# Cross attention and a mixture of experts: the second layer's bias moved from a TensorE product to VectorE

## What was changed

`b2` is no longer multiplied on PE. It is loaded as eight more rows of `rows`, turned with the other vectors at the start, and kept as columns of `cols` (`b2_col`). For the first 13 steps the score multiplication becomes (y + bias column) x score row in one DVE instruction, which for expert 0 writes the running sum directly. For the last three experts of batch 1, whose score goes into the hidden rows, three new DVE instructions (`add_bias`) add score row x bias column to the running sum: two ahead of the scaling of step 13, one ahead of that of step 15. The two PE products, the two ACT copies and their semaphores are gone. The reload of a spread row now waits for the addition of batch 0's expert (`acc_v`), not for its multiplication.

```diff
-        rows = sb("rows", [E * HC + 4, P])
-        cols = sb("cols", [P, E * HC + 4])
+        rows = sb("rows", [E * HC + 4 + E, P])
+        cols = sb("cols", [P, E * HC + 4 + E])
...
+        def b2_col(e):
+            return cols[:, E * HC + 4 + e:E * HC + 5 + e]
...
+            sp.dma_start(rows[E * HC + 4:, :], b2).then_inc(rows_loaded, 16)
...
-            sp.dma_start(b2_sb[:, :], b2).then_inc(tail_loaded, 16)
...
-                        sp.wait_ge(y_scaled, e + 1)
+                        sp.wait_ge(acc_v, e + 1)
...
-            def bias_term(b):
-                pe.wait_ge(score_copied, b + 1)
-                if not b:
-                    pe.wait_ge(sum_copied, STEPS - 1)
-                pe.matmul(bias_ps[b], b2_sb[:, :], score_t[:, b, :], start=True, stop=True).then_inc(bias_ready, 1)
...
             def turn_acc(b):
                 pe.wait_ge(acc_v, SCALED if b else E)
-                if not b:
-                    pe.wait_ge(bias_copied, 2)
+                if b:
+                    pe.wait_ge(bias_added, B * E - SCALED)
+                else:
+                    pe.wait_ge(score_copied, B)
...
-                if g == 2:
-                    bias_term(0)
...
-                if g == 11:
-                    bias_term(1)
...
-            def copy_bias(b):
-                act.wait_ge(bias_ready, b + 1)
-                act.copy(acc_t(b), bias_ps[b]).then_inc(bias_copied, 1)
...
-                dve.tensor_tensor(y, y, spread[:, e, :], ALU.mult).then_inc(y_scaled, 1)
-                dve.wait_ge(y_scaled, g + 1)
                 if e == 0:
-                    dve.wait_ge(bias_copied, b + 1)
-                else:
-                    dve.wait_ge(acc_v, g)
+                    dve.scalar_tensor_tensor(acc_t(b), y, b2_col(e), spread[:, e, :], ALU.add, ALU.mult) \
+                       .then_inc(acc_v, 1)
+                    return
+                dve.scalar_tensor_tensor(y, y, b2_col(e), spread[:, e, :], ALU.add, ALU.mult).then_inc(y_scaled, 1)
+                dve.wait_ge(y_scaled, g - b)
+                dve.wait_ge(acc_v, g)
+                if g >= SCALED - 3:
+                    dve.wait_ge(bias_added, 2 if g == SCALED - 3 else B * E - SCALED)
                 dve.tensor_tensor(acc_t(b), y, acc_t(b), ALU.add).then_inc(acc_v, 1)
+
+            def add_bias(g, after):
+
+                n = g - SCALED
+                dve.wait_ge(spread_in[g % E], 16 * B)
+                dve.wait_ge(acc_v, after)
+                if n:
+                    dve.wait_ge(bias_added, n)
+                dve.scalar_tensor_tensor(acc_t(1), spread[:, g % E, :], b2_col(g % E), acc_t(1), ALU.mult, ALU.add) \
+                   .then_inc(bias_added, 1)
...
             for g in range(B * E):
+                if g == SCALED:
+                    add_bias(SCALED, SCALED - 3)
+                    add_bias(SCALED + 1, SCALED - 3)
+                if g == SCALED + 2:
+                    add_bias(SCALED + 2, SCALED - 2)
                 if g >= SCALED:
                     scale_hidden(g)
```

More of the change, by code:

```diff
@@ L160, in xattn_moe @@
         wg_sb = sb("wg_sb", [P, E])
-        b2_sb = sb("b2_sb", [E, D])
         g_neg = sb("g_neg", [P, B, QT])
@@ L198, in xattn_moe @@
         rank_ps = [mx[:, 1, :], o_ps]
-        bias_ps = [pj, o_ps]
         score_ps = [mx[:, 1, :], o_ps]
@@ L302, in xattn_moe @@
         score_copied = sem("score_copied")
-        bias_ready = sem("bias_ready")
-        bias_copied = sem("bias_copied")
+        bias_added = sem("bias_added")
         hid_ready = sem("hid_ready")
@@ L644, in _ @@
             keep_awake(8)
-            pe.wait_ge(rows_loaded, 16 * 5)
-            pe.transpose(o_ps[:, 0:E * HC + 4], rows[:, :], ident[0:E * HC + 4, 0:E * HC + 4]) \
+            pe.wait_ge(rows_loaded, 16 * 6)
+            pe.transpose(o_ps[:, 0:E * HC + 4 + E], rows[:, :], ident[0:E * HC + 4 + E, 0:E * HC + 4 + E]) \
               .then_inc(cols_turned, 1)
@@ L724, in _ @@
                 else:
-                    pe.wait_ge(tail_loaded, 16 * 4)
+                    pe.wait_ge(tail_loaded, 16 * 3)
                     pe.wait_ge(max_done, (s + 2) * UNITS - 1)
@@ L805, in layer_two @@
                     pe.wait_ge(acc_v, g - 2)
-                elif g == 2:
-                    pe.wait_ge(bias_copied, 1)
                 elif g == 1:
@@ L970, in _ @@
             act.wait_ge(cols_turned, 1)
-            act.copy(cols[:, :], o_ps[:, 0:E * HC + 4]).then_inc(cols_ready, 1)
+            act.copy(cols[:, :], o_ps[:, 0:E * HC + 4 + E]).then_inc(cols_ready, 1)
             for i, at in enumerate(X_HALVES):
@@ L1016, in w2_high @@
             def w2_high(e):
-                act.wait_ge(tail_loaded, 16 * 4)
+                act.wait_ge(tail_loaded, 16 * 3)
                 act.wait_ge(k_lo_done, 2 * (STEPS - WB + e // 2 + 1))
@@ L1109, in _ @@
                     copy_sum(STEPS - 1)
-                if g in (1, 11):
-                    copy_bias(g // E)
                 if g == 7:
```

## What the kernel has to compute

```python
# x: (2, 512, 128) after the attention; input = layernorm(x)
probs = softmax(einsum('bsd,de->bse', input, Wg))
top_vals, top_idx = top_k(probs, 2);  top_vals /= sum(top_vals)
scores = sum(one_hot(top_idx, 8) * top_vals[..., None], axis=2)     # (2, 512, 8)
h = relu(einsum('ebsd,edh->ebsh', xm, W1) + b1)                     # hidden 256
y = einsum('ebsh,ehd->ebsd', h, W2) + b2
out = sum(y * scores[..., None], axis=experts)                      # added to x
```

## The kernel as it stood

| | |
|---|---|
| time, median of 3 runs | 332.81 us (332.77 to 333.28) |
| the profiled execution's own time | 332.77 us |
| its span | 331.0 us |
| PE busy | 322.6 us (97%) |
| DVE busy | 253.5 us (77%) |
| ACT busy | 213.8 us (65%) |
| POOL busy | 269.5 us (81%) |
| PE in the chain that ended last | 88% |
| granted PE clock, mean | 0.998 |

### One profiled run, no edit

One profiled execution on the slowest core, in us unless ns is written; L12 is line 12 of the kernel. 1 busy time (PEld: TensorE's weight loads), 2 busy tenths in 40 slices (PEclk: granted clock), 3 DMA queues, 4 the chain that ended last, 5 costly groups with the idle time before them and its releaser, 6 DMA issues.

```text
span 331.0 us, 6098 instructions
## 1 busy us (share of the span) xinstructions
PE 322.6 (97%) x2217; PEld 216.9 (66%) x2217; DVE 253.5 (77%) x398; ACT 213.8 (65%) x311; POOL 269.5 (81%) x182
## 2 busy tenths in 40 slices
PE   7889999999999999999999999999998999999996
PEld 6666665565748475665757484756693648888785
DVE  5979579988869796979678696969647457489476
ACT  2646587684949484766759494958633755587863
POOL 4739999998968996998888887879797699588773
PEclk9999999999999999999999999999999999999999
DMA  4360001111020211001010111010110107100531
GB/s 131 109 196 0 2 0 22 32 20 32 4 64 4 49 19 34 18 20 34 18 34 18 35 18 36 17 36 5 32 32 5 33 13 220 57 2 0 146 130 47
DMA packets 23570, 14.28 MB, mean 43 GB/s; under 512 B 13555, under 2 KB 18601, under 8 KB 23541
## 3 DMA queue, kind: packets, MB, share of 16 engines
q1 hardware_dynamic: 23245, 13.76, 15.5%
q10 hardware_dynamic: 296, 0.13, 0.1%
HBM read 13.14 MB, written 0.74 MB: 42 GB/s over the span
## 4 chain that ended last, share of the span: by engine, by line
PE 88%; POOL 4%; DVE 4%; DMA 1%; ACT 1%; issue 1%; SPq 0%; DVEq 0%; POOLq 0%
PE xo L596 22%; PE sc L572 21%; PE sc L481 6%; PE sc L482 5%; PE sc L483 5%; POOL psum_acc L1548 4%; PE mx L522 3%; PE xo L522 3%; PE sc L582 2%; PE xo L697 2%; PE sc L596 2%; PE mx L482 2%; PE mx L481 2%; PE mx L483 1%; PE mx L814 1%; DVE normed L1138 1%
## 5 line engine op out<-in xcount | busy, mean ns | idle before, releaser
L1548 POOL TENSOR_TENSOR psum_acc<-psum_acc,probs 111x1024 f32<-111x1024 f32 x40 | 98.6, 2465 | 5.0
L950 ACT ACTIVATE probs<-sc 111x1024 f32<-111x1024 f32 x94 | 93.3, 1026 | 14.0 <-PE sc L582 9.1
L572 PE MATMUL sc<-q_pair,k_pair 64*111 64x512 f32 x564 | 85.5, 407 | 0.0
L596 PE MATMUL xo<-probs,v_sb 111*64 111x512 f32 x360 | 80.6, 596 | 0.0
L1159 DVE TENSOR_REDUCE part_max<-mx 128x4 f32<-128x888 f32 x48 | 51.6, 1075 | 34.6 <-PE mx L522 34.6
L1548 POOL TENSOR_TENSOR psum_acc<-probs 111x1024 f32<-111x1024 f32 x16 | 38.4, 2397 | 19.7 <-ACT probs L950 19.4
L596 PEld LDWEIGHTS xo<-probs,v_sb 111*64 111x64 f32 x360 | 24.5, 137 | 44.1 <-issue 43.1
L572 PEld LDWEIGHTS sc<-q_pair,k_pair 64*111 64x111 f32 x564 | 42.4, 171 | 14.5 <-ACT probs L950 4.2
L1159 DVE TENSOR_REDUCE part_max<-xo 128x4 f32<-128x888 f32 x45 | 48.7, 1082 | 0.8
L954 ACT COPY o_t<-xo 128x512 f32<-128x512 f32 x15 | 8.8, 585 | 54.4 <-PE xo L596 54.4
L1555 POOL TENSOR_TENSOR psum_acc<-psum_acc,normed 111x1024 f32<-111x1024 f32 x12 | 28.6, 2382 | 12.7 <-DVE normed L1181 10.4
(11 more groups left out here) (294 smaller groups left out, 647.6 us busy)
## 6 DMA issues: line engine op xcount, KB each, us to landing
spread<-score_rows SPq DMA_DIRECT2D x16, 256.0 KB, 5.2
recips<-recip_rows SPq DMA_DIRECT2D x30, 128.0 KB, 2.9
w_raw<-in_L_ffn_W SPq DMA_DIRECT2D x8, 128.0 KB, 2.2
x_tok<-in_x SPq DMA_DIRECT2D x2, 256.0 KB, 3.1
wv_raw<-in_L_xattn_Wkv SPq DMA_DIRECT2D x4, 128.0 KB, 2.5
wout_sb<-in_L_xattn_Wout SPq DMA_DIRECT2D x1, 512.0 KB
wqk_raw<-in_L_xattn_Wq SPq DMA_DIRECT2D x7, 64.0 KB, 1.9
wqk_raw<-in_L_xattn_Wkv SPq DMA_DIRECT2D x7, 64.0 KB, 2.1
```

The costliest lines, as they stand in the source:

```text
L572: mm = pe.matmul(tile_ps(s, kt)[0:KP, h, :], k_pair[r, s % QKB, k_part, at], q_pair[r, s % QKB, q_part, :], start=(fresh and k_part + q_pa ...
L596: mm = pe.matmul(out_ps(s)[h * HD:(h + 1) * HD, :], v_sb[0:KP, s // 2 % 2, kt, at:at + HD], probs[0:KP, e % RING, h, :], start=(kt == 0), ...
L950: act.activation(probs[0:KP, e % RING, :, :], tile_ps(s, kt)[0:KP, :, :], ACT.Exp).then_inc(exp_done, 1)
L1548: pool.tensor_tensor(psum_acc[0:KP, s % 2, :, :], first, probs[0:KP, e % RING, :, :], ALU.add) \
```

## Timing with the edit

Run time stayed within half a per cent, up by 0.34%.

| | before | after |
|---|---|---|
| median of 8 runs | 332.84 us (332.76 to 333.37) | 334.31 us (333.46 to 334.79) |
| ratio, with its 95% interval | | 1.0034 (1.0024 to 1.0043) |
| the profiled execution: time, span | 332.77, 331.0 us | 334.79, 333.0 us |
| busy PE / DVE / ACT / POOL | 322.6 / 253.5 / 213.8 / 269.5 us | 322.1 / 254.6 / 212.8 / 269.8 us |

The kernel is slower by about 1.1 us by the ratio. The profiled execution of after is the slowest of its eight, so its span differs by more, 2.0 us.

What follows compares the result with a forecast made beforehand. DVE after spread row 5's landing was taken to set the end: -1.05 (first product) + 2.2 (additions) + 0.1 (multiplications) - 0.24 (idle) = +1.0 us, the start perhaps 0.1 us; forecast 333.6 us, range 332.2 to 334.6.

Steps and rivals of the forecast that it cites:

- The direction and the mechanism: Last 15 us: the end hangs on DVE's last remainder subtraction after spread row 5 lands; slower, chance 0.55.
- The tail is not TensorE's: Last 15 us: paced by something other than TensorE; removing the second product's pair frees TensorE alone, which then waits.
- The 1.50 us of idle time before the scaling of expert 5's hidden rows: DVE's idle stretch ending at 316.82 us: a wait for spread row 5 to land, not for TensorE.
- The gain by the first product: Ahead of batch 1's score copy: score copy and spreads come 1.05 us earlier, so row 5 lands near 315.75 us.
- The price of the additions: DVE after row 5's landing: three bias additions add 3 x 0.72 = 2.2 us; the idle stretch can't take the first two.
- The slower multiplications: DVE after row 5's landing: two slower fused multiplications add 0.13 us.
- The start: Start of the kernel: the additional load and wider transposition cost perhaps 0.1 us.
- The strongest way to the other side: Tail: spreads land well before 316.8 us, additions fit the idle stretch, DVE work hides behind TensorE: 331.2 us; faster, chance 0.18.
- TensorE's 2.1 us: Two bias products removed from TensorE: four instructions in two pairs, a pair about 1.05 us, so about 2.1 us.

## Looking back

### Why the prediction was right

The main cause of the measured outcome is the three bias additions that DVE gained in the last 15 us of the kernel. Once spread row 5 of the second batch has landed there, DVE works without a gap up to its last subtraction, and the end hangs on that. Without these three the changed kernel took 332.08 us, a ratio of 0.9968 to the kernel before on that chip; with them the ratio is 1.0034. They cost 0.66%, 2.2 us, and turn a gain of 1.1 us into a loss of 1.1 us. The traces say the same: from the landing of row 5 to the last subtraction it is 8.74 us without the additions and 10.95 us with them.

Point by point:

- The forecast was 333.6 us (332.2 to 334.6), slower by 0.8 us against the median of before then known, though the terms added up to +1.0 us, or +1.1 us with the start. Measured were 334.31 us against 332.84 us, and +1.1 us by the ratio. The direction and the mechanism held. That the sum fits so closely is partly luck, as small misses of its terms go both ways.
- **The tail is not TensorE's.** The page's chain gives TensorE 88% of the span, yet when the second batch's bias product, 1.05 us of TensorE, was taken out of the kernel before, the time stayed where it was (ratio 0.9993, 0.9981 to 1.0005). TensorE is busy nearly up to the end, but it works ahead of DVE there.
- **The 1.50 us of idle time before the scaling of expert 5's hidden rows was a DMA's.** The profile of before names TensorE; the forecast read it as the landing of spread row 5. In the kernel before, the bank that this scaling reads was finished at 316.12 us, 0.70 us before the scaling started. With the additions left out of the changed kernel, or with only the second product left out of the kernel before, the same wait was put down to the spread DMA, 2.61 and 2.23 us long.
- **The gain by the first product, which lies ahead of the scores of batch 1, was put at 1.05 us and is about 1.25 us.** No run takes this product away alone, but all eight traces have the time from the turning of batch 0's scores to that of batch 1's: 36.52 to 36.57 us in the three kernels with the product, 35.25 to 35.30 us in the five without it. The changed kernel without its additions, so with this gain, the change of the start and the slower multiplications together, was 1.1 us faster than the kernel before. In the profiled execution of the changed kernel this gain isn't to be seen: row 5 landed at 316.89 us against 316.82 us. The start was 0.7 us later there, and the row landed 8.44 us after the first spread's issue (308.45 us) against 7.67 us before (309.15 us). Both vary from execution to execution: the six other traces have 7.81 to 8.24 us for the second.
- **The price of the additions.** 0.72 us each was forecast; the trace has 1.56 us for the pair and 0.66 us for the third, 2.22 us against the 2.2 us of the forecast. Three instructions of their form, put into DVE's wait for the first spread row, cost nothing (332.00 us, ratio 0.9965). So it was right that the idle stretch just ahead of the scaling couldn't take them: they need the very rows that end it.
- **The slower multiplications.** The forecast put two of them behind the landing, 0.13 us. The traces have three there, which cost 0.05 to 0.07 us each, 0.19 us together.
- **The start.** The forecast had 0.1 us for the additional load and the wider transposition. The start alone, in the kernel before, gave a ratio of 1.001 (1.000 to 1.002), about 0.3 us, so the 0.1 us is neither confirmed nor refuted. In that execution the context's statistics began 0.28 us later than before, but the chain passed through filler matmuls of TensorE, and in six traces with the same start these statistics began anywhere from 4.84 to 5.69 us.

The strongest way to the other side, the additions hidden in the idle stretch and most of TensorE's 2.1 us kept (331.2 us), failed at both ends: the additions can't start before row 5 lands, and only half of TensorE's gain lies ahead of something that waits for it.

What stays open is the part of the 1.1 us that the start took: its interval reaches from nothing to 0.7 us.

### What to carry to other kernels

Before moving work off a busy engine, find in the stage concerned what is waited for last: here half of the TensorE work removed was worth about 1.25 us and the other half nothing that could be measured, and the three DVE instructions added behind the last landing cost 2.2 us, nearly their full 0.75 us each. An idle stretch can take added work only if that work doesn't need what ends the stretch; 4.3 us stood idle a few microseconds earlier, and the same instructions with operands already there cost nothing in it. A DVE instruction with two SBUF operands should be put where GpSimd is idle, or be given a PSUM operand.

### What the runs showed of the hardware that was not expected

- **DVE and GpSimd take turns when the DVE instruction reads two SBUF tensors.** With the three additions placed behind the last scaling, beside GpSimd's subtractions, two of them took 1.56 and 1.57 us in place of 0.75 us, GpSimd's subtractions 1.75 us in place of 1.30 us, and the kernel 336.28 us (ratio 1.0102). With one operand in PSUM at the same place they took 0.75 us, GpSimd's 1.30 us, and the ratio was 1.0034. The Trainium skill (SBUF — State Buffer, Who interferes with whom) states that a DVE instruction with two SBUF inputs contends with a GpSimd instruction that reads SBUF, that the ports they share are an exclusive lock, and that the order of issue decides who is blocked. The trace agrees: each slow addition ended about 0.55 us after a GpSimd instruction did.
- **After one wait near the end TensorE came back at its lower clock level.** In that slow kernel TensorE waited 2.84 us for the sum; from 328 us on its granted clock was 0.50, the 1.2 GHz level, and the four instructions that turn the sum took 1.12 us against 0.60 us in the changed kernel. With the PSUM operand the same wait was 1.79 us, the granted clock stayed at 1.00, and they took 0.66 us.
- **The first microseconds differ between executions.** Six filler matmuls took 0.94 us in some profiled executions and 1.33 to 1.65 us in others, with the same start of the kernel, and the first projection began between 8.06 and 9.01 us. The granted clock reads 1.00 in all these windows, so no row says why. The Trainium skill (TensorE: Matmul & The Clock Gate, What's actually happening) states that TensorE starts at the lower level and is raised by activity at a point that varies from run to run; that would fit, but no row here shows it.
